# Half score steps on one half of the array's rows, set beside maxima on the other, in an eight-core attention layer

**Trace summary.** The page is one execution under the profiler, slowest core; times in us unless marked ns, Lnnn a source line. Parts: engine busy times, 40 slices in busy tenths (PEclk is TensorE's granted clock), DMA queues, the critical chain, the costliest instruction groups (busy, mean ns, idle before and its releaser), DMA issues.

```text
span 339.7 us, 15506 instructions; the slowest of 8 cores (334.8 to 339.7 us)
## 1 busy us (share of the span) xinstructions
PE 308.0 (91%) x6776; PEld 212.1 (62%) x6776; DVE 249.8 (74%) x538; ACT 215.5 (63%) x317; POOL 72.9 (21%) x213
## 2 busy tenths in 40 slices
PE   8759999999999998999798999899998898878995
PEld 8335665556767764666556666566776666665773
DVE  2697289987757797889688798888998888960022
ACT  1324443436757684686566777788787787878932
POOL 5189345631312102021100101010102001010010
PEclk9979999999979999999999999999999999999999
DMA  6997799783140000014000000000000000000000
GB/s 172 265 207 182 116 136 199 110 174 64 50 77 18 4 7 17 2 34 88 17 4 19 5 5 4 2 5 4 19 4 17 7 2 4 4 5 13 8 4 15
DMA packets 10274, 17.76 MB, mean 52 GB/s; under 512 B 2410, under 2 KB 5434, under 8 KB 10186
## 3 DMA queue, kind: packets, MB, share of 16 engines
q1 hardware_dynamic: 9040, 14.23, 19.4%
q0 software_dynamic: 1024, 2.47, 4.3%
q10 hardware_dynamic: 144, 0.07, 0.1%
HBM read 9.02 MB, written 0.53 MB: 28 GB/s over the span
## 4 chain that ended last, share of the span: by engine, by line
PE 70%; DVE 10%; issue 7%; DMA 5%; ACT 5%; POOL 2%; SPq 1%; POOLq 0%; ACTq 0%; DVEq 0%
PE ctx_ps L1134 19%; PE banks L1059 14%; PE banks L1100 10%; PE banks L1041 9%; PE banks L1022 8%; DVE row_max L873 7%; DMA values<-core_x 4%; PE banks L1181 4%; ACT probs L730 4%; PE banks L1008 1%; PE banks L1200 1%; DVE bn L787 1%; PE banks L972 1%; POOL shared L619 1%; PE banks L1071 1%
## 5 line engine op out<-in xcount | busy, mean ns | idle before, releaser
L873 DVE TENSOR_REDUCE row_max<-banks 128x1 f32<-128x512 f32 x288 | 181.0, 683 | 28.1 <-PE banks L1059 20.4
L730 ACT ACTIVATE probs<-banks,pow_out 128x1008 f32<-128x1008 f32 (+3 forms) x164 | 162.3, 1034 | 36.4 <-PE banks L1100 34.2
L1134 PE MATMUL ctx_ps<-probs,values 128*32 128x126 f32 (+1 forms) x2656 | 86.1, 266 | 5.4 <-issue 4.9
L1059 PE MATMUL banks<-keys,queries 59*64 59x512 f16 (+3 forms) x704 | 86.4, 359 | 3.2 <-DVE shared L929 1.1
L1134 PEld LDWEIGHTS ctx_ps<-probs,values 128*32 128x32 f32 x2656 | 64.5, 110 | 22.8 <-issue 19.8
L1100 PE MATMUL banks<-queries,keys 59*64 59x126 f16 (+1 forms) x2656 | 69.0, 215 | 5.6 <-ACT probs L730 2.6
L1100 PEld LDWEIGHTS banks<-queries,keys 59*64 59x64 f16 x2656 | 52.5, 107 | 18.0 <-issue 11.5
L665 POOL TENSOR_SCALAR_AFFINE_SELECT probs<-probs 62x126 f32<-62x126 f32 x64 | 18.7, 293 | 146.8 <-ACT probs L730 146.3
L1059 PEld LDWEIGHTS banks<-keys,queries 59*64 59x64 f16 x704 | 28.2, 105 | 30.1 <-DVE row_max L873 14.9
L1041 PE MATMUL banks<-wvT,shared 128*128 128x256 f32 x128 | 33.4, 392 | 0.7 <-DVE row_max L873 0.6
L1022 PE MATMUL banks<-shared,wkT 128*128 128x512 f32 x64 | 30.9, 622 | 0.6 <-ACT shared L689 0.3
(11 more groups left out here) (122 smaller groups left out, 232.2 us busy)
## 6 DMA issues: line engine op xcount, KB each, us to landing
values<-core_x SPq DMA_DIRECT2D x8, 512.0 KB, 13.7
keys<-halves SPq DMA_DIRECT2D x32, 128.0 KB, 5.4
keys<-halves POOLq DMA_DIRECT2D x16, 128.0 KB, 4.9
keys<-core_key_rows SPq DMA_DIRECT2D x16, 88.0 KB
queries<-max_turned SPq DMA_DIRECT2D x64, 0.5 KB
shared<-core_xqp SPq DMA_DIRECT2D x1, 640.0 KB, 9.6
queries<-ctx_sb SPq DMA_DIRECT2D x4, 144.0 KB, 5.5
shared<-core_xq SPq DMA_DIRECT2D x4, 126.0 KB
```

The source lines that it names most:

```text
L730: nc.scalar.activation(probs[:, s % PSLOTS, :, 0:w], scores[:, 2 * (s % 2):2 * (s % 2) + 2, 0:w], ACT.Exp, scale=pow_out[:, 5:6]).then_inc ...
L873: nc.vector.reduce_max(row_max[:, slot, e, n, c:c + 1], bank, AXX).then_inc(max_done, 1)
L1059: last = nc.tensor.matmul(bank[head_rows(x, 64), at:at + w], queries_of(g, x, e, slice(RS * r, RS * (r + 1))), keys_of(g, x, e, T * c, w), ...
L1134: last = nc.tensor.matmul(ctx_ps[32 * i:32 * i + 32, first:TQ], values[:, v0:v0 + 32], probs[:, slots[x], e, at:at + TQ - first], start=(k ...
```

**Timings so far.**

| | before |
|---|---|
| time, median of 3 runs | 342.79 us |
| span of the profiled execution (slowest core) | 339.7 us |
| spans of the 8 cores | 334.8 to 339.7 us |
| the core's mean granted TensorE clock | 0.989 |
| PE busy | 308.0 us (91%), 6776 matmuls |
| DVE busy | 249.8 us (74%) |
| ACT busy | 215.5 us (63%) |
| POOL busy | 72.9 us (21%) |

**Task.**

```python
# x: (1, 4096, 256), 16 heads of 16, float32
def attention(x, wq, wk, wv, wo):
    q, k, v = heads(x @ wq.T), heads(x @ wk.T), heads(x @ wv.T)
    scores = einsum('bhqd,bhkd->bhqk', q, k) / sqrt(16)
    scores = where(tril, scores, -10000.0)              # causal, 4096 x 4096
    ctx = einsum('bhqk,bhkd->bhqd', softmax(scores), v)
    return merge(ctx) @ wo.T

def ffn(x, W_r, W_k, W_v, mu_r, mu_k):
    x_prev = x shifted by one token (zero first)
    xr, xk = mu_r * x + (1 - mu_r) * x_prev, mu_k * x + (1 - mu_k) * x_prev
    r = sigmoid(xr @ W_r.T)
    return r * (square(relu(xk @ W_k.T)) @ W_v.T)

x = x + attention(layernorm(x), ...)
x = x + ffn(layernorm(x), ...)
```

**Change tried.**

- A score step is preceded in the order by a step "half". Where another step stands between the two, "half" computes the scores on the row half that the last maximum did not use, and "score" those on the other; where the two are adjacent, the score step is whole as before.
- The order string is new throughout.
- The parts of the maxima are laid out by run, turned with one transpose for each run, and written to a buffer of two slots laid out so that one transfer serves both heads x: 32 transfers of maxima instead of 64.
- Waits of TensorE, ScalarE and VectorE that an earlier step already implies are dropped, and where two waits stand together the one that ends later stands first. Writers of the key halves wait only for the transfers that read them.

The diff, cut to its core:

```diff
-MAX_ROWS = 2 * 2 * 2
-MINI_ROWS = 2 * 2
+RUN_ROWS = 2 * 2
+TURNED_SLOTS = 2
...
-            scores += [("score", R, g, b, h) for h in range(2)]
+            scores += [(kind, R, g, b, h) for h in range(2) for kind in ("half", "score")]
...
 ORDER = (
-    "llllkkllkllklkqlkkllvkkkkqkklvqkklqkkqkkqkkkvkkqkkvkqkkqkvqqqqvvlvqkkkvlkkvvvkmmmmlkmlmkkkkkvmvmkvmv",
...
+    "kkllklqllkklllkkvklvlklqlkqqqkkkkqkkvvkkkkkkkkqlvqvqvqkkkkqqqkkvqvlkvkvvvkvkkvvmkmmmkmlklmlvlkkkvmmm",
...
+    "smsmsmpmmssssmpmsmsfssmssmmpssmmssmpmmssmsmsvmfspmsmspmsssmmpmssmmpmssmsmsmmpfmmmsssmsmmpmmssssmpmsm",
+    "smssmpmsmsssmpmsmsfmsmpsssmmpmmssmpmsmsmfssmpmmssmsspmmssmpmmmssmsmsmpmsmssmspmsmsssmpmmpssfmssmssmm",
+    "pmmssmssmpmmssmsspfmmmsssspmssmmssmpmmsmspmfffmsfspssffssssfsfsppsssspssfsspsssspsssspsssspsssspsspf",
...
+    max_rows, apart = 0, {}
+    for step, after in zip(plan, plan[1:]):
+        if step[0] == "max":
+            max_rows = step[5]
+        elif step[0] == "half" and after[0] != "score":
+
+            apart[step[1:]] = 1 - max_rows
...
-                wait_bands(eng, which - HSLOTS)
+                part = part_of[which - HSLOTS]
+                eng.wait_ge(low_placed[part], 16 * 2)
+                eng.wait_ge(high_placed[part], 16 * 4)
...
-            return 16 * (8 if R == 0 else 4)
+            return 16 * (4 if R == 0 else 2)
...
-                        for x in range(2):
-                            to = queries[64 * e + KX:64 * e + KX + 2, 2 * (g % 2) + x, g // 2]
-                            sp.dma_start(to[:, RS * 2 * R:RS * (2 * R + 2)].rearrange("k (r q) -> k r q", q=RS),
-                                         max_turned[4 * e:4 * (e + 1), slot, RS * x:RS * (x + 1)]).then_inc(m_loaded[unit(R, g)], 16)
-                            if R == 0:
-                                sp.dma_start(to[:, QM:QS], max_turned[MAX_ROWS + 2 * e:MAX_ROWS + 2 * (e + 1), slot, RS * x:RS * (x + 1)])\
-                                    .then_inc(m_loaded[unit(R, g)], 16)
+                        to = queries[64 * e + KX:64 * e + KX + 2, 2 * (g % 2):2 * (g % 2) + 2, g // 2]
+                        turned = max_turned[2 * e:2 * e + 2, unit(R, g) % TURNED_SLOTS]
+                        sp.dma_start(to[:, :, RS * 2 * R:RS * (2 * R + 2)], turned[:, :, 0:2 * RS]).then_inc(m_loaded[unit(R, g)], 16)
+                        if R == 0:
+                            sp.dma_start(to[:, :, QM:QS], turned[:, :, 2 * RS:3 * RS]).then_inc(m_loaded[unit(R, g)], 16)
...
-                    slot, n = unit(R, g) % MAX_SLOTS, max_columns(R)
+                    runs = len(runs_of(R))
                     act.wait_ge(work_ready, u + 1)
-                    if R:
-                        act.wait_ge(m_loaded[unit(R - 1, g)], m_loads(R - 1))
-                    nc.scalar.copy(max_turned[0:n, slot], bank[0:n].bitcast(F16)[:, 0:P]).then_inc(max_turned_ready, 1)
+                    if unit(R, g) >= TURNED_SLOTS:
+                        R0, g0 = UNITS[unit(R, g) - TURNED_SLOTS]
+                        act.wait_ge(m_loaded[unit(R0, g0)], m_loads(R0))
+                    to = max_turned[:, unit(R, g) % TURNED_SLOTS, :, 0:RS * runs].rearrange("p x (r q) -> p x r q", r=runs)
+                    turned = bank[0:RUN_ROWS].bitcast(F16)[:, 0:P * runs].rearrange("p (r x q) -> p x r q", r=runs, x=2)
...
-                        _, R0, g0, b0, _ = score_steps[s - PSLOTS]
+                        _, R0, g0, b0, h0 = score_steps[s - PSLOTS]
                         if b0 < 0:
                             act.wait_ge(work_ready, unit_of["mini_pv", g0] + 1)
-                        else:
+                        elif h0 == 0:
                             act.wait_ge(values_done, number["pv", R0, g0, b0] + 1)
                     nc.scalar.activation(probs[:, s % PSLOTS, :, 0:w], scores[:, 2 * (s % 2):2 * (s % 2) + 2, 0:w], ACT.Exp,
...
+            def score_buffer_free(score):
+
+                R, g, b, h = score
+                s = score_unit[score]
+                if s >= 2:
+
+                    pe.wait_ge(probs_ready, s - 1)
+                else:
+                    for early_step in before_scores[2 * s:2 * s + 2]:
+                        wait_released(pe, early_step)
+                if (b, h) == (0, 0):
+                    pe.wait_ge(m_loaded[unit(R, g)], m_loads(R))
+
+            def score_rows(score, heads):
+
+                R, g, b, h = score
+                out = scores[:, 2 * (score_unit[score] % 2):2 * (score_unit[score] % 2) + 2]
+                for kb, at, first in BLOCKS[R][b]:
+                    columns = slice(RS * (2 * R + (first > 0)), RS * (2 * R + 2))
+                    for e in heads:
+                        for half in range(2):
+                            last = nc.tensor.matmul(out[head_rows(half, 64), e, at:at + TQ - first],
+                                                    keys_of(g, h, e, P * kb + 64 * half, 64),
+                                                    by_run(queries_of(g, h, e, columns)), start=True, stop=True,
+                                                    tile_position=(64 * e, 64 * half))
+                return last
...
                 elif kind == "project":
                     _, which, oc = step
                     name = "wq" if which == "q" else "wk"
-                    pe.wait_ge(wT_ready, number["wturn", name] + 1)
-                    pe.wait_ge(xT_ready, number["xturn", which, NC - 1] + 1)
+                    if oc == 0:
+                        pe.wait_ge(xT_ready, number["xturn", which, NC - 1] + 1)
+                    if oc == 0 and which in ("q", 0):
+                        pe.wait_ge(wT_ready, number["wturn", name] + 1)
                     bank = own_bank(u)
...
-                    n = max_columns(R)
                     pe.wait_ge(max_parts_ready, unit(R, g) + 1)
-                    nc.tensor.transpose(own_bank(u)[0:n].bitcast(F16)[:, 0:P], max_parts[:, unit(R, g) % MAX_SLOTS, 0:n], eye_h[:])\
-                        .then_inc(work_ready, 1)
+                    bank = own_bank(u)
+                    for r in range(len(runs_of(R))):
+                        last = nc.tensor.transpose(bank[0:RUN_ROWS].bitcast(F16)[:, P * r:P * (r + 1)],
+                                                   max_parts[:, unit(R, g) % MAX_SLOTS, r], eye_h[:])
+                    last.then_inc(work_ready, 1)
+                elif kind == "half" and step[1:] in apart:
+
+                    score_buffer_free(step[1:])
+                    score_rows(step[1:], (apart[step[1:]],))
                 elif kind == "score":
                     _, R, g, b, h = step
-                    s = number[step]
-                    pe.wait_ge(m_loaded[unit(R, g)], m_loads(R))
-                    if s >= 2:
-
-                        pe.wait_ge(probs_ready, s - 1)
-                    else:
-                        for early_step in before_scores[2 * s:2 * s + 2]:
-                            wait_released(pe, early_step)
-                    out = scores[:, 2 * (s % 2):2 * (s % 2) + 2]
+                    out = scores[:, 2 * (number[step] % 2):2 * (number[step] % 2) + 2]
                     if b < 0:
+                        score_buffer_free(step[1:])
...
+                    elif step[1:] in apart:
+                        last = score_rows(step[1:], (1 - apart[step[1:]],))
                     else:
-                        for kb, at, first in BLOCKS[R][b]:
-                            columns = slice(RS * (2 * R + (first > 0)), RS * (2 * R + 2))
-                            for e in range(2):
-                                for half in range(2):
-                                    last = nc.tensor.matmul(out[head_rows(half, 64), e, at:at + TQ - first],
-                                                            keys_of(g, h, e, P * kb + 64 * half, 64),
-                                                            by_run(queries_of(g, h, e, columns)), start=True, stop=True,
-                                                            tile_position=(64 * e, 64 * half))
+                        score_buffer_free(step[1:])
+                        last = score_rows(step[1:], (0, 1))
                     last.then_inc(scores_ready, 1)
                 elif kind == "mini_pv":
...
```

More of the change, by code:

```diff
@@ L192 @@
 ORDER = (
-    "llllkkllkllklkqlkkllvkkkkqkklvqkklqkkqkkqkkkvkkqkkvkqkkqkvqqqqvvlvqkkkvlkkvvvkmmmmlkmlmkkkkkvmvmkvmv",
[L194 to L201, removed]
+    "kkllklqllkklllkkvklvlklqlkqqqkkkkqkkvvkkkkkkkkqlvqvqvqkkkkqqqkkvqvlkvkvvvkvkkvvmkmmmkmlklmlvlkkkvmmm",
+    "kkkvkvvmkmmmmmmmkmmmkkvkkkvvmkmmmvmmmmkmmmkkkkmmmkmmmmmmmmkkvmmmmmvmmssvmssmmskmmsssmsppmssmvmpmmpms",
+    "ssvkmmmskskmsvmsmsppmsssfmmpmspkmkmssssmppmssmfmsspmpmskmvmmmssmsklmsssmmppssmmvmssmssmmppmmssssmpmm",
+    "msfpmmfmsmsmspmssmsmspmmfssfpmmssvsslmpmmfvmssfmkmmkffpfpmmmsmsfssmmfmmsmsssmppmmssmsvmsmsfsmmvmfsss",
+    "mmmspkmmssmpmmpmfmmmmfsmsssmfmpmspkmsfmssmssmfkpmmssfvmssmmpmsssmmsffpmsmssspmfmpsmsmmsfmkmmsssmmpmm",
```

(54 more changed lines are left out.)

**Estimate beforehand.** TensorE and VectorE were taken to share the limit in the long middle. Split steps' 8 us on the path plus 1 us for waits and transfers made 342.8 - 9 = 334 us, range 325 to 343 us.

**After the run.** Change in run time: -3.7%.

| | before | after |
|---|---|---|
| time, median | 342.51 us (5 runs) | 329.26 us (5 runs) |
| ratio | | 0.9633, 95% interval 0.9586 to 0.9680 |
| span of the profiled execution (slowest core) | 339.7 us | 327.5 us |
| TensorE busy / instructions on its queue, semaphore instructions among them | 308.0 us / 13,922, 370 | 305.8 us / 13,775, 183 |
| start of the 93rd to start of the 319th maximum on VectorE ("the stage") | 173.8 us | 163.5 us |

What follows compares the result with a forecast made beforehand.

Steps and rivals of the forecast that it cites:

- A split step saves 0.12 to 0.33 us, 55 of them 11 us, 8 us on the path: Score steps with two maxima: 0.54 to 0.75 us becomes 0.42 us; at 0.2 us each, 11 us of TensorE, 8 us through.
- the 0.21 us between two pairs of matmuls of maxima: On TensorE, the next pair starts 0.21 us later, read as half the rows in use and the other empty.
- The reordered waits and the halved transfers lie beside the path; 1 us: Reordered waits and halved transfers of maxima were taken to lie beside the path and given 1 us.
- TensorE's saving is worth something only until VectorE runs without gaps; three quarters pass: In the stage of maxima, VectorE's gaps of perhaps 30 us let three quarters of TensorE's 11 us through: 8 us.
- The end is not shortened: From 305 to 325 us ScalarE is busy 17.4 of 20 us with exponentials after the last maximum; no shortening claimed.
- The way to slower, scores that come late because a split step holds its buffer: ScalarE gets scores late, 0.05 to 0.1 us in each of 164 exponentials; near 350 us, slower by over 2% at 0.12.

**Why the time fell, and where the prediction was right and wrong.**

The main cause of the 3.7% is the satisfied waits that TensorE no longer makes: waits whose answer an earlier step of the same queue already implies. The kernel before with nothing but those dropped took 331.2 us against 339.3 us beside it (0.9741, interval 0.9649 to 0.9833). The changed kernel with only those put back took 337.1 us against 331.6 us. The waits went from 370 to 183 semaphore instructions on TensorE's queue. Two things came of it between the 93rd and the 319th maximum, called the stage here, a stretch that shrank from 173.8 to 166.2 us by this alone. The larger is pauses in TensorE's instruction stream: before the change it stood still, inside steps that wait for nothing, at the ends of blocks of 256 instructions, for 5.8 us in the median core between 120 and 300 us; with the waits dropped, for 0.0 us in the median core. A block of instructions is there only when its DMA packet has landed, and TensorE went on 1.2 to 1.7 us after that landing at each such break. The smaller, about 2 us, is what is left of the 7.6 us, and I take it for the waits' own time.

That dropping the waits brings the time is shown by these two runs. That it does so through the pauses is read from single profiles, and the count of waits alone does not set them: with two more waits ahead of each score step of the kernel before, the pauses fell from 5.8 to 2.2 us and the time rose by only 1 us. Why fewer semaphore instructions let the fetch run further ahead was not tested.

- **The prediction: 334 us, range 325 to 343, faster by over 2% at 0.54.** Measured 329.26 us, a gain of 13 us where 9 us were forecast. The direction and the range held, but by luck: the sum inside was made of the wrong terms.
- **A split step saves 0.12 to 0.33 us, 55 of them 11 us, 8 us on the path.** This step failed, and it carried the forecast. The number of split steps was right (54). But in the stage, which has 43 of them, making all of them whole again cost 1.3 us, 0.03 us each. The overlap that was to be won was mostly there already. I read the 0.21 us between two pairs of matmuls of maxima as one row half empty, while one pair lasts 0.40 us and six score matmuls stand between the two. In the kernel before, in the changed kernel and in the one with whole steps, two maxima on opposite rows take 0.39 to 0.41 us together, the length of one. The mechanism itself exists: with the halves on the wrong rows the stage is 3.1 us longer than with the right ones.
- **The reordered waits and the halved transfers lie beside the path; 1 us.** This term was mis-sized: TensorE's dropped waits alone measured 8 us (331.2 against 339.3 us). For the transfers and the waits of ScalarE and VectorE it was right in size: the old order with all the new waits and transfers has the same stage (166.2 us) as with TensorE's waits alone, and the stretch from there to the last exponential is 0.8 us shorter. The prediction treated the waits as one item. On ScalarE, which has idle time, dropping them brought nothing in the stage; on TensorE, busy at 92% of the middle, they stood on the path.
- **The sign was on the page.** The group of the pv matmuls had 4.9 us of idle time with the releaser "issue", and the waits of TensorE from 160 to 280 us gave it 3.3 us in 5 breaks of up to 1.2 us. I took no account of it. These 3.3 us were the largest wait of TensorE in that stretch, and the 4.9 us are over a third of the 13 us that the change won.
- **TensorE's saving is worth something only until VectorE runs without gaps; three quarters pass.** VectorE did take up time that TensorE gave free: its reductions from 160 to 280 us went from 147 to 161, at 683 ns each, and its busy time from 102.7 to 108.7 us. The limit was not reached, and the three quarters were not measured.
- **The end is not shortened.** Wrong by 1.7 us: from the 319th maximum to the last exponential 22.5 us became 20.8 us. Putting TensorE's waits back makes it 22.2 us.
- **The way to slower, scores that come late because a split step holds its buffer,** was not seen: ScalarE's busy time from 240 to 280 us rose from 31.99 to 33.89 us.
- **The new order** brings about 1.4 us of the stage (166.2 to 164.8 us, both with whole steps), and nothing that the whole time shows.

Taken apart one step after the other, the stage shrank by 7.6 us through TensorE's waits, 0 through transfers and the other engines' waits, 1.4 through the order and 1.3 through the halves, 10.2 us in all with rounding. These are differences of single profiled executions, and two profiles of the changed kernel differ by 0.3 us; only the first is also shown by repeated timing.

**What to carry to other kernels.**

On an engine that bounds the kernel, wait only where the answer can still be no: a wait that an earlier step of the same queue already implies is an instruction of its own when another wait stands beside it. Idle time that ends with "issue" in the middle of a step is a lead and not noise; if it returns at the same steps on several cores, count the instructions between such breaks before looking at data. Before a gain by overlap is counted, look whether the matmuls on the other half already run in that time, and time a half-sized change alone, since four changes under one name hid here which of them worked.

**What the runs showed of the hardware that was not expected.**

- TensorE's instruction stream held up this kernel of many small matmuls, for 5.8 us of 180 us before the change. In all the profiles no block of 256 instructions was used earlier than 1.1 us after its packet had landed, and almost none earlier than 1.2 us; a packet takes about 1.0 us. A score step's 16 matmuls with their loads take 0.33 us and the 64 instructions of a pv step 1.0 us, so by an estimate from these two half a block is gone in 1.3 to 2 us.
- Breaks of this kind were 0.3 to 1.8 us long. Four ends of blocks broke on all 8 cores, the others on some.
- Two waits put ahead of a step that already had two cost 164 semaphore instructions of 51 ns, 8.4 us in the records, and 1 us of the kernel's time (ratio 1.0031, interval 0.9988 to 1.0074): neither the count nor the recorded duration of waits prices them. Dropping 188 brought 8 us (0.9741).
